# Adding the skip product D x on VectorE in eight 128-wide instructions, and loading x, B, C after the gate

### What does this kernel compute?

```python
Y_diag = jnp.einsum('bcgls,bgHcls,bcsgHp->bclgHp', CB, Lmat, xdt)
...
Y_off = jnp.einsum('bclgn,bcgHpn,bgHcl->bclgHp', Cc, prev, jnp.exp(dA_cs))
y = (Y_diag + Y_off).reshape(b, l, NHEADS, HEADDIM) + x * D_skip[None, None, :, None]
y = y.reshape(b, l, D_INNER)
y = y * jax.nn.silu(z)
yg = y.reshape(b, l, NGROUPS, D_INNER // NGROUPS)
yg = yg * jax.lax.rsqrt(jnp.mean(yg * yg, axis=-1, keepdims=True) + EPS)
y = yg.reshape(b, l, D_INNER) * norm_w
return y @ out_proj_w.T
```

### What was edited?

The sum with the product of GpSimd becomes four instructions for each half, each (x times D) plus Y for one tile of 128 channels; GpSimd's product and its waits are gone. `dx` is still the tile that takes the result. The load of x, B and C of chunk c + 2 moves behind the wait for the gate of chunk c, ahead of the load of z.

```diff
                 def body(c, r, prev, prev2, nxt, second=True):
 
-                    if second:
-                        sp.wait_ge(sem("off_ready"), c + 1)
-                        sp.wait_ge(sem("dx_made"), c + 1)
-                        load_xbc(sp, c + 2, r)
                     if prev:
                         store_x1(c - 1, 1 - r)
...
                     if second:
                         sp.wait_ge(sem("gated"), c + 1)
+                        load_xbc(sp, c + 2, r)
                         load_z(sp, c + 2, r)
...
-                def skip_part(c, r):
-
-                    pool.wait_ge(sem(f"xbc_loaded{r}"), turn(c, r) * 16 + 16)
-                    pool.tensor_tensor(dx[:, :, :], xz[:, r, 0:CT, :], mx.dskip[:, :].unsqueeze(2).broadcast_to([P, CT, P]),
-                                       ALU.mult).then_inc(sem("dx_made"), 1)
...
-                    if nxt:
-                        pool.wait_ge(sem("gated"), c + 1)
-                        skip_part(c + 1, 1 - r)
...
-                skip_part(0, 0)
...
                         dve.wait_ge(sem("y_summed"), c * 2 + half + 1)
-                        dve.wait_ge(sem("dx_made"), c + 1)
-                        dve.tensor_tensor(part.rearrange("p t l -> p (t l)"), y_pair[:, half, :],
-                                          part.rearrange("p t l -> p (t l)"), ALU.add).then_inc(sem("skip_added"), 1)
+                        for t in range(tiles.start, tiles.stop):
+                            ins = dve.scalar_tensor_tensor(out=dx[:, t, :], in0=xz[:, r, t, :], scalar=mx.dskip[:, t:t + 1],
+                                                           in1=y_flat[:, t * P:(t + 1) * P],
+                                                           op0=ALU.mult, op1=ALU.add)
+                        ins.then_inc(sem("skip_added"), 1)
                         dve.wait_ge(sem("skip_added"), c * 2 + half + 1)
```

### What does the profiler show before the change?

One profiled execution on the slowest core, in us unless ns is written; L12 is line 12 of the kernel. 1 busy time (PEld: TensorE's weight loads), 2 busy tenths in 40 slices (PEclk: granted clock), 3 DMA queues, 4 the chain that ended last, 5 costly groups with the idle time before them and its releaser, 6 DMA issues. The chain is left out here.

```text
span 1181.1 us, 14728 instructions
## 1 busy us (share of the span) xinstructions
PE 1083.3 (92%) x4886; PEld 820.9 (70%) x4886; DVE 839.5 (71%) x1144; ACT 371.2 (31%) x646; POOL 185.1 (16%) x174
## 2 busy tenths in 40 slices
PE   5999999995798898988985989999999999999998
PEld 2767888874365555555553878888888888888886
DVE  4865957595689999898983665757677684857575
ACT  3442534255122324242413232323223232323221
POOL 1100000401435344444441000000000000000000
PEclk8999999997799999999997989999999999999999
DMA  5661423244223333333373320301136140302001
GB/s 191 216 202 45 140 66 107 59 128 133 82 84 115 112 111 115 111 115 111 93 212 132 137 72 1 99 8 55 52 89 195 51 162 0 107 0 88 1 1 72
DMA packets 74926, 114.25 MB, mean 97 GB/s; under 512 B 5200, under 2 KB 46160, under 8 KB 74896
## 3 DMA queue, kind: packets, MB, share of 16 engines
q1 hardware_dynamic: 65632, 87.66, 23.3%
q0 software_dynamic: 8544, 24.91, 6.6%
q10 hardware_dynamic: 720, 1.31, 0.4%
HBM read 78.20 MB, written 35.65 MB: 96 GB/s over the span
## 5 line engine op out<-in xcount | busy, mean ns | idle before, releaser
L77 PE MATMUL ps<-gT_h,gu_h 128*128 128x512 f32 x512 | 201.3, 393 | 10.3 <-DVE gu_l L1463 6.8
L78 PE MATMUL ps<-gT_l,gu_h 128*128 128x512 f32 x512 | 200.8, 392 | 0.0
L79 PE MATMUL ps<-gT_h,gu_l 128*128 128x512 f32 x512 | 200.6, 392 | 0.0
L1531 DVE TENSOR_TENSOR hid<-sg,ps 128x512 f32<-128x512 f32 x64 | 43.8, 686 | 143.7 <-PE ps L79 94.1
L77 PE MATMUL ps<-hT_h,win_h 128*128 128x512 f32 (+1 forms) x304 | 125.1, 412 | 6.4 <-ACT xraw L615 3.5
L78 PE MATMUL ps<-hT_l,win_h 128*128 128x512 f32 (+1 forms) x304 | 122.3, 402 | 0.0
L79 PE MATMUL ps<-hT_h,win_l 128*128 128x512 f32 (+1 forms) x304 | 121.0, 398 | 0.0
L77 PEld LDWEIGHTS ps<-gT_h,gu_h 128*128 128x128 f32 x512 | 97.1, 190 | 31.4 <-issue 7.1
L79 PEld LDWEIGHTS ps<-gT_h,gu_l 128*128 128x128 f32 x512 | 97.1, 190 | 20.4
L78 PEld LDWEIGHTS ps<-gT_l,gu_h 128*128 128x128 f32 x512 | 97.2, 190 | 20.2
L77 PE MATMUL ps<-dn_h,hs_h 128*128 128x512 f32 x256 | 100.0, 391 | 2.0 <-DVE hs_l L1513 2.0
(11 more groups left out here) (183 smaller groups left out, 1938.9 us busy)
## 6 DMA issues: line engine op xcount, KB each, us to landing
xz_scratch<-stage SPq DMA_DIRECT2D x72, 256.0 KB, 2.3
ffn_raw<-w_gu SPq DMA_DIRECT2D x32, 512.0 KB, 3.2
xz<-xz_scratch SPq DMA_DIRECT2D x16, 640.0 KB, 4.4
xz<-xz_scratch SPq DMA_DIRECT2D x16, 512.0 KB, 3.6
ffn_raw<-w_down SPq DMA_DIRECT2D x16, 512.0 KB, 4.4
win_raw<-w_in SPq DMA_DIRECT2D x8, 580.0 KB, 4.8
xblk<-x POOLq DMA_DIRECT2D x4, 1024.0 KB, 7.4
wm<-w_mod POOLq DMA_DIRECT2D x4, 1024.0 KB, 6.3
```

The lines of the kernel that those rows point to most:

```text
L77: pe.matmul(out, lh, rh, start=(start and i == 0), stop=False)
L78: pe.matmul(out, lh, rl, start=False, stop=False)
L79: last = pe.matmul(out, ll, rh, start=False, stop=(stop and i == n - 1))
L1531: dve.tensor_tensor(hid[:, j, :], sg[:, j % 2, :], up_bank[j % 2], ALU.mult)\
```

### How long did it take before?

| what | value |
|---|---|
| median of 3 runs | 1184.83 us (1184.02 to 1186.48) |
| the profiled execution: its own time / its span | 1182.72 us / 1181.1 us |
| busy share of PE, DVE, ACT, POOL | 92%, 71%, 31%, 16% |
| one chunk of the scan (500.00 to 520.26 us): PE, DVE, ACT, POOL busy | 17.92, 18.32, 6.15, 8.95 us of 20.26 |
| sum of Y and `dx`, 128x512 (L1082), mean | 685 ns |
| mask of C B out of PSUM, 128x128 (L1028), mean | 279 ns |
| PE waits in 520 to 541 us: for yoff L1049, state L1063, xn_s L1122 | 1.1, 1.0, 0.5 us |
| PE idle before the output product at 625.13 us | 4.36 us |
| granted PE clock over 420 to 460 us / 306 to 307 us | 1.00 / 0.50 |

### Did it help?

The edit cost 4.4% of the run time.

The changed kernel took 1235.62 us (median; 1235.57 to 1241.08) against 1185.51 us for the kernel before (median of four executions, 1184.02 to 1186.48): a ratio of 1.0435 with a 95% interval of 1.0413 to 1.0457, 50.1 us slower. The two profiled executions stand at 1235.57 and 1182.72 us.

The account below looks back on a forecast made before the run. TensorE and VectorE, handing work over almost without a gap, bound the scan, so delays count in each of 14 chunks. 43 us without the clock gave 1228 us, 20 us for the clock 1248 us; range 1220 to 1268.

Parts of the forecast that it names:

- That C times B would wait: In the scan, the product of C and B waits for the load behind the gate: about 528.0 instead of 523.25 us.
- The term without the clock, 43 us: Over the scan's chunks, late load plus narrow instructions, less what is absorbed: 3.1 us a chunk, 43 us in all.
- 3.7 us of delay: On TensorE, the states behind C times B start at 528.4 instead of 524.73 us, 3.7 us later.
- 1.0 us absorbed: TensorE's later wait of 1.0 us for VectorE's state absorbs that much of the delay, leaving 2.7 us.
- 0.4 us of narrow instructions: On VectorE, four narrow instructions take 1.1 us instead of 0.69; only the second half's 0.4 us lies open.
- The clock, 20 us: TensorE's clock halves after almost 5 us idle, in about six chunks of ten: 1.4 us a chunk, 20 us more.
- That the rest would be hidden: The low part of y on VectorE shrinks by 0.9 us from 2.00, hidden because VectorE then waits for C times B.
- The way to no loss: Load of x lands within VectorE's own work: 0.9 us less 0.4 won in 14 chunks, about 1178 us; faster 0.03.

### Why was the prediction right?

**The cause, outright.** The kernel is 50.1 us slower because the load of x, B and C leaves only after the gate, 0.8 us after the moment at which TensorE is free for its first reader, C times B (512.39 against 511.64 us in one chunk). TensorE then waits 4.7 us in each chunk for the load, and its clock falls in that wait. With that load alone moved in the kernel before, the time was 1236.1 us, as with the whole change (1235.6); with B and C loaded early and all else as changed, it was 1185.7 us, as before (1185.5). Both were measured.

**That C times B would wait: right.** The prediction put its start at 528.0 us, 4.5 us behind the end of the gate (523.53 us); measured were 4.2 us (512.21 to 516.42), since the load landed in 3.9 us rather than 4.4.

**The term without the clock, 43 us: too large, and this is the term that was mis-sized.** With matmuls whose result nobody reads put into the wait, which keep the clock at 1.00, the kernel took 1212.6 us: 27 us more than before. A chunk then falls into three parts, measured in the timelines (us, mean of ten chunks from 344 to 600 us, in brackets the range):

| part of one chunk | before | after | after, TensorE kept busy |
|---|---|---|---|
| end of the gate to the start of the states | 1.2 | 4.7 (4.4 to 4.8) | 4.5 (4.3 to 4.7) |
| start of the states to the transposes of x | 7.9 | 8.1 (7.7 to 9.2) | 6.5 |
| transposes of x to the end of the gate | 11.0 (10.9 to 11.2) | 11.4 (11.3 to 11.6) | 11.4 (11.3 to 11.6) |
| one chunk | 20.17 | 24.23 | 22.47 |

The prediction reckoned 3.7 us of delay less 1.0 us absorbed plus 0.4 us of narrow instructions, 3.1 us a chunk. At full clock the delay was 3.3 us (4.5 less 1.2). Absorbed were 1.4 us (7.9 less 6.5), not 1.0: beside TensorE's wait for the state, its wait of 0.3 us for the modulated g ahead of the output product had vanished too. The narrow instructions cost their 0.4 us (1.11 us for four, in place of 0.68; 11.4 less 11.0 in the table). That is 2.3 us a chunk. In the profiled execution of that kernel the last twelve of the 14 chunks lost 27 us in this way, the first two 8 us, and 2 us came back behind them, 33.6 us in all against the profiled execution of the kernel before. It was the slowest of its four executions, whose median lies 27 us over that kernel's; where the others were faster stays open.

**The clock, 20 us: near in size, by two errors that offset each other.** The prediction took it to fall in six chunks of ten at 2.3 us, which is half of the 4.7 us that it took the clock to stay low. It fell in all 14 chunks: the four state instructions took 3.0 to 3.6 us wherever all four are on record, against 1.98 before. Each fall cost less, 1.8 us a chunk (24.23 less 22.47), and together 23 us. In most chunks the clock was back within some 3 us, as in these windows of one chunk (us; busy time of PE, PEld, DVE, ACT, POOL; granted clock; DMA share; GB/s); in three of the 14 it stayed low for 4 to 6 us.

```profile
492.00:493.00 1.00, 0.65 (x3) 0.65 (x4) 0.00 (x0) 0.62 (x1) 0.00 (x0) 0.50 0.80 328
...
494.00:495.00 1.00, 1.00 (x3) 0.47 (x2) 1.00 (x3) 0.00 (x0) 0.00 (x0) 0.50 0.00 0
495.00:496.00 1.00, 1.00 (x3) 0.33 (x2) 1.00 (x1) 0.00 (x0) 0.00 (x0) 0.83 0.00 0
496.00:497.00 1.00, 1.00 (x6) 0.80 (x5) 0.94 (x2) 0.71 (x2) 0.00 (x0) 1.00 0.00 0
```

That the wait would bring a fall could be read from the trace before: after 4.36 us of idleness at the end of the scan the clock was at 0.50 while TensorE was busy again. The Trainium skill, page TensorE: Matmul & The Clock Gate, section Part 1: The HAM clock gate, says that "the default state is throttled, and activity releases the throttle". The trace agrees: the clock was at 0.50 from 517 to 521 us, with TensorE idle up to 516.4, and 1.00 over 344 to 600 us with work in that wait.

**The sum.** The forecast was 1248 us, and 1235.6 were measured: the term without the clock was 16 us too large, the clock's 3 us too small.

**That the rest would be hidden: right.** The low part of y (what is left of y beside its rounded part) fell from 2.00 to 1.23 us, by 0.8 where 0.9 was forecast, and VectorE then waited 2.78 us for C times B. The Trainium skill, page SBUF — State Buffer, section SBUF: two separate sides, says that a VectorE instruction with two SBUF inputs and a GpSimd one that reads SBUF lock each other out for whole instructions. The trace agrees: the low part of y, both inputs in SBUF, took 2.00 us beside GpSimd's product and the copy behind it and 1.23 without them, and the four narrow instructions, one input of which lies in PSUM, took 1.12 us beside GpSimd's work and 1.11 with GpSimd idle but for the first 0.2 us.

**The way to no loss** was that the load lands within VectorE's own work. It did not: VectorE ran out of work at 514.6 us, and the load landed at 516.4. For that case 1178 us were forecast. With B and C loaded early, so that no engine waited for the load, the exchange of GpSimd's product for narrow VectorE work won nothing (1185.7 us): the 0.77 us won at the low part of y stood against 0.46 us of waiting for ScalarE's squares, which the forecast had left out, and 0.43 us of narrow instructions.

### What carries over to other kernels?

When a buffer's reader changes, look at which load must now wait for that reader, and at who reads the freed slot first. Here a product cheap on either engine kept the slot for 18 us longer, and the loss lay in the 128 KB beside it that were loaded with it and needed at once. Splitting the transfer by when its parts fall free and when they are first read gave back the whole of it here. And a wait of TensorE like this one, 4.7 us in each chunk, is to be priced with the clock behind it: here that came to nearly as much (23 us) as all the rest (27 us).

### What did the runs show of the hardware?

The clock fell behind shorter waits than the 4.36 us seen before: with B and C first behind the gate TensorE waited 2.7 to 3.0 us in each chunk of 344 to 600 us, the clock then went to 0.50, in one of these chunks 1.4 us after the wait had ended, and the states there took 2.61 us instead of 1.88. Behind the waits of some 1.1 us for VectorE in the kernel before it stayed at 0.99 on average. Filling the wait with 4.2 us of matmuls whose result nobody reads kept it at 1.00 and made the kernel 23 us faster. One DMA of 640 KB landed in 3.9 us and one of 128 KB in 2.1 us, so 1.8 us of the wait were bytes and 2.1 us were there for the small one too. GpSimd's copy of the segment columns took 1.29 us beside the low part of y and 0.48 us in the changed kernel, where it ran apart from it.
